# GpSimd's addition of the scaled sums moved ahead of its pair sum, and the pair sum behind its step's masks

## The chip, the cores and the metric

One Trainium2 chip. The program runs on all 8 of its cores, the same instructions on each with one batch of the input. A time is the device time of the slowest core in microseconds (us). Before the change it is 614.25 us, the median of three runs (613.27 to 615.74).

The engines in this text: TensorE (PE in the profile, PEld its weight loads), VectorE (DVE), ScalarE (ACT), GpSimd (POOL), and SyncE (SP), which issues the transfers here.

## The reference

Two layers of graph attention on x of 2048 nodes by 256 features, with one adjacency matrix for all batches. Cut to what matters here, layer 0 is:

```
h = relu(layernorm(x));  q, k, v = h @ W.T + b, in 4 heads of 64
scores = clip(q . k / 8, -10, 10), and -10 where adj == 0
attn   = softmax(scores) over each chunk of 256 keys by itself
ctx    = sum over the 8 chunks of attn @ v
out    = layernorm(ctx @ Wo.T + bo + h) * gamma + beta
x      = x + out
```

Because each chunk has its own softmax, each chunk's product with the values is divided by its own sum before the eight are added. Layer 1 (a second attention with leaky scores, softmax over all nodes, elu, and the residual) follows and is not touched.

## The kernel before

Layer 0 is worked in eight passes (`it` 0 to 7): four blocks of 512 queries, and for each block two passes with two heads each. A pass has eight steps (`c` 0 to 7), one for each chunk of 256 keys. All engines run the same 64 steps in code order, tied by semaphores, and TensorE's scores run two steps ahead (`LEAD`). In one step:

- TensorE multiplies two tiles of scores for the chunk two steps ahead (`score`, L439), spreads the reciprocals of a chunk seven steps back over the partitions (`broadcast`, L466), and multiplies the present chunk's exponentials with the values (`weigh`, L448). In odd steps it also adds up the sums of two chunks (`total`, L460). Some steps have a side product (queries, the output projection L474, layer 1's projection).
- VectorE clips the two score tiles (`clip`, L690). Between them it scales the product of the chunk seven steps back (`scale`, L712, `LAG = 7`). In the steps that the table `MASKS` names, it then makes a chunk's masks from the adjacency: the bound (L669) and the 0/1 mask (L670, semaphore `m01_made`). In steps 1 and 5 it first makes the reciprocals of the last four chunks' sums: `invert` (L696), and `high_rec` and `low_rec` (L702, L706), which split a reciprocal into two parts. In steps 1, 5 the sums come back from a small transfer (`gather`, L317) and the parts leave by another (`scatter`, L328).
- ScalarE takes the exponential of each clipped tile (L921), saves the product (L929), the sums (L935) and does the bound's second half (L941).
- GpSimd adds the two exponential tiles of the chunk (`pair_up`, L1093), which halves TensorE's work in `total`. It then adds a scaled product into the context (`add`, L1103 for a pass's first, L1106 for the others). In some steps it multiplies gamma (`gain`), takes inverse roots (`root`), adds a bias to a block (`bias`, L1114, step 0 of passes 3, 5, 7, and `shift`, L1120, step 1), or makes a product for layer 1's weights (`layer1_product`, L1129, pass 1).

The adjacency comes in as int32 tiles through two buffers. SyncE issues the tile two ahead when a tile's masks are done (`load_adj`, L286), in one queue with the gathers, the scatters, the stores of finished rows (`store_x1`) and the loads of input rows (`load_xin`, L339).

Of the kernel before, what the change touches and what calls it, by code (L numbers as in the profile page):

```python
# [26 lines left out]
NC = N // CH  # L27
# [44 lines left out]
def sum_values(pe, held, tiles):  # L72

    for jt in tiles:
# [10 lines left out]
NIT0 = NI * KC  # L85
# [5 lines left out]
HC = NC // 2  # L91
# [9 lines left out]
FIRST_MASKS = 4  # L101
FIRST_BOUNDS = (0, 1, 3, 4, 4)
MASKS = ((2, 0, 1, 1, 1, 1, 1, 1), (1, 0, 1, 0, 1, 1, 0, 1),
         (1, 1, 0, 1, 1, 0, 1, 1), (1, 0, 0, 0, 0, 0, 1, 0), (0, 1, 1, 1, 0, 1, 0, 0), (1, 0, 0, 0, 1, 1, 0, 0))


BY_SCALAR = (2 * (NI - 1), 2 * (NI - 1) - 1)
# [3 lines left out]
def stage_layer0(nc, d, held):  # L111
# [120 lines left out]
    for it, counts in enumerate(MASKS):  # L232
        for c, count in enumerate(counts):
            masks[it, c] = range(g, g + count)
            g += count

    def first_masks(b):

        return range(FIRST_BOUNDS[b], FIRST_BOUNDS[b + 1]) if b >= 0 else ()
# [36 lines left out]
    with nc.Block() as block:  # L276

        @block.sync
        def _(sp):
# [71 lines left out]
            for it in range(NIT0):  # L351
                n = it // 2 - 1
                for c in range(NC):
                    if it == 1 and c == 1:

                        sp.wait_ge(v_done, KC * NI)
                        sp.dma_start(bo_row[:, :], d["bo"].partition_broadcast(P)).then_inc(bo_in, 16)
                    hf = (it * NC + c) // HC - 1
                    if hf >= 0 and c % HC == 0:
                        gather(hf)  # L360
                    if hf >= 0 and c % HC == 1:
                        scatter(hf)
                    if it == NIT0 - 2 and c == 2:
                        sp.wait_ge(xin_in, 16 * (NI - 1))
                        load_xin(NI - 1)
                    if it % 2 and it >= 5 and c == 5:
                        store_er(n - 1)
                    if it == NIT0 - 1 and c == 3:

                        sp.wait_ge(edged, NI * NC)  # L370
                        sp.wait_ge(m01_made, NI * NC)
                        sp.dma_start(sel_rows, d["sel_rows"][:, 0:HC, :]).then_inc(rows_in, 16)
                    if it % 2 == 0 and it >= 4 and c == 1:
                        store_x1(n - 1)
                    if it % 2 == 0 and it >= 2 and c == 1:
                        load_xin(n)
                    for g in masks.get((it, c), ()):
                        if g + AS < NI * NC:
                            load_adj(g + AS)
# [267 lines left out]
        def _(dve):  # L647
# [46 lines left out]
            def invert(hf):  # L694
                dve.wait_ge(den_moved, hf * 64 + 64)
                dve.reciprocal(den_t[:, :], den_t[:, :]).then_inc(inverted, 1)  # L696

            def high_rec(hf):
                dve.wait_ge(inverted, hf + 1)
                if hf:  # L700
                    dve.wait_ge(rec_moved, hf * 32)
                dve.tensor_copy(rec_t[:, 0, :], den_t[:, :]).then_inc(rec_hi, 1)  # L702

            def low_rec(hf):
                dve.wait_ge(rec_hi, hf + 1)
                dve.tensor_tensor(rec_t[:, 1, :], den_t[:, :], rec_t[:, 0, :].bitcast(F32),  # L706
                                  ALU.subtract).then_inc(rec_lo, 1)
# [111 lines left out]
            for it in range(NIT0):  # L819
                g0 = it * NC  # L820
                for c in range(NC):
                    g = g0 + c + LEAD
                    for t in range(TPC):
                        if g < NIT0 * NC:
                            if g >= EXS:

                                dve.wait_ge(num_done, g - EXS + 1)
                                dve.wait_ge(summed, g - EXS + 1)
                            clip(g, t)
                        if t == 0:  # L830
                            hf = (g0 + c) // HC - 1
                            if hf >= 0 and c % HC == 1:
                                invert(hf)
                            if g0 + c >= LAG:
                                scale(*divmod(g0 + c - LAG, NC), ps_r[:, :])
                            if hf >= 0 and c % HC == 1:
                                high_rec(hf)
                                low_rec(hf)
                    if it == 1 and c in TERM_STEPS:
                        layer1_sum(*divmod(c - min(TERM_STEPS), KC))  # L840
                    for m, hv in due("residual", it, c):
                        add_residual_h(m, hv, ps_p[:, :].rearrange("p (t f) -> p t f", t=2))
                        statistics(0, m, hv, finish=False)
                    for m, hv in due("add_x", it, c):
                        add_x(m, hv)
                        statistics(1, m, hv, finish=False)
                    for m in masks.get((it, c), ()):
                        mask(m)
# [238 lines left out]
        def _(pool):  # L1087
            def pair_up(g):
                pool.wait_ge(probs, 2 * g + 2)
                if g >= PSS:  # L1090

                    pool.wait_ge(den_done, (g - PSS) // 2 + 1)
                nc.gpsimd.tensor_tensor(pair_sum[:, g % PSS], ex[:, g % EXS, 0], ex[:, g % EXS, 1],  # L1093
                                        ALU.add).then_inc(summed, 1)

            def add(it, c):

                pool.wait_ge(scaled, it * NC + c + 1)
                dst = ctx_of(it)
                if c == 1:  # L1100
                    if it >= 3:
                        pool.wait_ge(y_proj, 2 * ((it - 3) // 2 + 1))
                    nc.gpsimd.tensor_tensor(dst, num_slot(it, 0), num_slot(it, 1), ALU.add).then_inc(added, 1)  # L1103
                else:
                    pool.wait_ge(added, it * (NC - 1) + c - 1)
                    nc.gpsimd.tensor_tensor(dst, dst, num_slot(it, c), ALU.add).then_inc(added, 1)  # L1106
# [54 lines left out]
            for it in range(NIT0):  # L1161
                for c in range(NC):
                    g = it * NC + c + LEAD
                    if g < PAIRED:
                        pair_up(g)
                    for m, hv in due("gain", it, c):
                        gain(m, hv)
                    old_it, old_c = divmod(it * NC + c - LAG, NC)
                    if old_it >= 0 and old_c:
                        add(old_it, old_c)  # L1170
                    if it == 1 and c + 1 in TERM_STEPS:
                        layer1_product(*divmod(c + 1 - min(TERM_STEPS), KC))
                    for m, hv in due("root", it, c):
                        root(0, m, hv)
                    for m, hv in due("root1", it, c):
                        root(1, m, hv)
                    if it % 2 and it >= 3 and c < 2:
                        (bias, shift)[c](it // 2 - 1)
# [486 lines left out]
```

## Time and profile before

| | us |
|---|---|
| median of three runs | 614.25 |
| the profiled execution | 618.28 |
| span of its slowest core (5), first to last instruction | 616.1 |
| spans of its eight cores | 606.3 to 616.1 |
| busy on core 5: TensorE | 571.0 (93%) |
| VectorE | 507.2 (82%) |
| ScalarE | 322.4 (52%) |
| GpSimd | 284.8 (46%) |
| mean of one: clip (L690), exponential (L921), pair sum (L1093), add (L1106), scale (L712) | 1.218, 1.058, 2.418, 1.343, 0.667 |
| TensorE, from an even step's first score to the next step's, core 5, and from an odd one's | 147.58 - 143.59 = 4.0, and 152.44 - 147.58 = 4.9 |
| first exponential of the steps: core 4, the other cores | 53.6, and 48.7 to 51.2 |
| VectorE's waits for gathers, on each core, in 10 or 11 steps | 11.7 to 13.0 |

The profiled execution's own time is 2.2 us over its slowest core's span. Its eight cores lie 10 us apart, and the time is that of the slowest, so it matters on which core something happens. The share of busy time is an average over a first part (to about 50 us), the 64 steps (to about 390 us), a transition, and layer 1 (from about 427 us), where GpSimd is almost idle.

### The profile page before, as it was taken

To read this page: it belongs to the slowest core of one execution; us is meant where nothing else is said; L and a number is where in the kernel's file an instruction comes from. 1 tells how busy PE (TensorE), PEld (TensorE's weight loads), DVE (VectorE), ACT (ScalarE), POOL (GpSimd) and SP (SyncE) were. 2 spreads that over 40 slices of the span, in tenths; PEclk is the share of its full clock that TensorE was granted. 3 is DMA by queue.
4 is the path that set the end of the run, shared out by engine and by line. 5 is a ranking of instruction groups with operands and counts; after the bars stand their busy time and mean duration, and the time that the engine had idled before them with its cause. 6 is when DMAs were issued, how large, how long until landed. Compare 5 with 4: busy or idle time off the path is not lost. (4 is left out here: it accounts for less than half of the span.)

```text
span 616.1 us, 10335 instructions; the slowest of 8 cores (606.3 to 616.1 us)
## 1 busy us (share of the span) xinstructions
PE 571.0 (93%) x3854; PEld 213.9 (35%) x3854; DVE 507.2 (82%) x659; ACT 322.4 (52%) x563; POOL 284.8 (46%) x188
## 2 busy tenths in 40 slices
PE   3999999899899997999999999787999999999975
PEld 2662223223233233333233333364333333323311
DVE  4549988888998898667995577794999999999994
ACT  2546877567684766764867666326991201201201
POOL 1204456777688887567888669920000200200201
PEclk9999999989999999899999999999999999999998
DMA  7831333223230024210012000311620011020011
GB/s 201 179 103 35 103 116 74 69 70 106 72 93 15 4 56 124 68 36 4 5 43 66 3 22 3 139 36 35 141 68 1 1 39 32 1 68 3 2 34 35
DMA packets 34682, 35.46 MB, mean 58 GB/s; under 512 B 8888, under 2 KB 25144, under 8 KB 34632
## 3 DMA queue, kind: packets, MB, share of 16 engines
q1 hardware_dynamic: 34632, 34.79, 20.3%
q8 instruction: 31, 0.51, 0.3%
q14 instruction: 19, 0.16, 0.1%
HBM read 29.82 MB, written 4.23 MB: 55 GB/s over the span
## 5 line engine op out<-in xcount | busy, mean ns | idle before, releaser
L1093 POOL TENSOR_TENSOR pair_sum<-ex 128x1024 f32<-128x1024 f32 x63 | 152.3, 2418 | 109.4 <-ACT ex L921 109.4
L690 DVE SCALAR_TENSOR_TENSOR ex<-ps_s,mask_log 128x1024 f32<-128x1024 f32 x128 | 155.0, 1218 | 42.4 <-PE ps_s L439 41.9
L921 ACT ACTIVATE ex<-ex 128x1024 f32<-128x1024 f32 x128 | 135.4, 1058 | 78.1 <-DVE ex L690 77.8
L439 PE MATMUL ps_s<-qT,kT 64*128 64x512 f32 x512 | 143.4, 630 | 12.4 <-DVE ex L690 12.1
L448 PE MATMUL ps_n<-ex,vt 128*32 128x512 f32 x1024 | 125.4, 608 | 0.0
L1307 PE MATMUL ps_n<-pr,hT 128*32 128x512 f32 x1024 | 122.4, 594 | 1.7 <-DVE pr L1386 1.0
L1386 DVE SCALAR_TENSOR_TENSOR pr<-rho,tau,m 128x1024 f32<-128x1024 f32 x96 | 120.8, 1325 | 0.0
L1569 POOL TENSOR_TENSOR fill<-whall,einv 128x512 f32<-128x512 f32 x8 | 14.0, 1764 | 168.7 <-DVE einv L1410 168.7
L439 PEld LDWEIGHTS ps_s<-qT,kT 64*128 64x128 f32 x512 | 51.3, 188 | 78.0 <-DVE ex L690 37.6
L1320 PE MATMUL ps_d<-pr,vrep 128*32 128x512 f32 x480 | 62.3, 593 | 4.5 <-DVE pr L1386 4.5
L1106 POOL TENSOR_TENSOR ctx<-ctx,num 128x512 f32<-128x512 f32 x44 | 59.1, 1343 | 0.3
L1307 PEld LDWEIGHTS ps_n<-pr,hT 128*32 128x32 f32 x1024 | 33.6, 110 | 72.2 <-issue 58.9
L448 PEld LDWEIGHTS ps_n<-ex,vt 128*32 128x32 f32 x1024 | 27.0, 110 | 88.6 <-issue 83.6
L929 ACT COPY num<-ps_n 128x512 f32<-128x512 f32 x64 | 37.3, 583 | 24.0 <-PE ps_n L448 20.4
L466 PE MATMUL ps_r<-rec,sel 64*128 64x512 f32 x57 | 43.8, 768 | 0.9 <-DMA rec<-rec_t 0.9
L712 DVE TENSOR_TENSOR num<-ps_r,num 128x512 f32<-128x512 f32 x59 | 39.4, 667 | 3.0 <-PE ps_r L466 1.7
L1386 DVE SCALAR_TENSOR_TENSOR pr<-pair_sum,tau,m 128x1024 f32<-128x1024 f32 (+1 forms) x34 | 38.7, 1212 | 1.4 <-PEq L276 0.9
L941 ACT ACTIVATE mask_log<-mask_log,minus_lim 128x1024 int8<-128x1024 int8 x32 | 36.3, 1141 | 3.6 <-DVE mask_log L669 3.6
L669 DVE TENSOR_SCALAR mask_log<-adjt 128x1024 int8<-128x1024 int32 x32 | 31.0, 968 | 3.1 <-DMA adjt<-in_adjT 3.1
L460 PE MATMUL bank<-pair_sum,onehot 128*32 128x512 f32 x252 | 33.3, 592 | 0.0
L670 DVE TENSOR_SCALAR m<-adjt 128x1024 int8<-128x1024 int32 x32 | 31.6, 987 | 0.0
L1320 PEld LDWEIGHTS ps_d<-pr,vrep 128*32 128x32 f32 x480 | 15.9, 110 | 41.1 <-issue 26.8
(170 smaller groups left out, 536.0 us busy)
## 6 DMA issues: line engine op xcount, KB each, us to landing
adjt<-in_adjT SPq DMA_DIRECT2D x32, 512.0 KB, 4.2
ex<-in_x SPq DMA_DIRECT2D x4, 512.0 KB, 9.2
kT<-s_er SPq DMA_DIRECT2D x1, 2048.0 KB, 10.2
rho<-s_er SPq DMA_DIRECT2D x2, 1024.0 KB, 10.8
xo<-s_x SPq DMA_DIRECT2D x4, 512.0 KB, 9.5
out<-eb SPq DMA_DIRECT2D x8, 256.0 KB, 2.3
xin<-in_x SPq DMA_DIRECT2D x3, 512.0 KB, 4.8
s_x<-y SPq DMA_DIRECT2D x3, 512.0 KB, 3.3
```

What stands on the lines that cost most here:

```text
L439: mm = pe.matmul(ps_s[:, t, h, :], kT[half(h), it % 2, jt * P:(jt + 1) * P], qT[half(h), it % 2, :], start=True, stop=True)
L448: mm = pe.matmul(ps_n[e:e + QUARTER, :], vt[:, it % 2, c * TPC + t, e:e + QUARTER], ex[:, (it * NC + c) % EXS, t, e // DH, :], start=(t == ...
L466: pe.matmul(dst, sel[:, g % 2 * 2 + g % HC // 2, :], rec[:, g // HC % 2, :], start=True, stop=True).then_inc(spread, 1)
L690: dve.scalar_tensor_tensor(out=ex[:, g % EXS, t, :, :], in0=ps_s[:, t, :, :], scalar=-LIM, in1=mask_log[:, it // KC % 2, c * TPC + t, :].u ...
L712: dve.tensor_tensor(num_slot(it, c), src, num_slot(it, c), ALU.mult).then_inc(scaled, 1)
L921: nc.scalar.activation(e, e, ACT.Exp).then_inc(probs, 1)
L929: nc.scalar.copy(num_slot(it, c), ps_n[:, :]).then_inc(num_saved, 1)
L1093: nc.gpsimd.tensor_tensor(pair_sum[:, g % PSS], ex[:, g % EXS, 0], ex[:, g % EXS, 1], ALU.add).then_inc(summed, 1)
L1106: nc.gpsimd.tensor_tensor(dst, dst, num_slot(it, c), ALU.add).then_inc(added, 1)
L1307: mm = pe.matmul(ps_n[e:e + QUARTER, t % 2, a, :], vq(jt, t % KC * PH + hh)[:, o:o + QUARTER], pr[:, step % PRS, hh, part(a)], start=(jt = ...
L1320: mm = pe.matmul(ps_d[q:q + 32, t % 2, :], factor(jt, t % KC * PH + hh), pr[:, step % PRS, hh, part(a)], start=(jt == 0), stop=(jt == NT - ...
L1386: dve.scalar_tensor_tensor(out=pr[:, step % PRS, hh, i], in0=rho[t][:, hh, i], scalar=tau[:, jt, h:h + 1], in1=m01[:, jt, first + i.start: ...
```

## The change

Four edits. On GpSimd, `add` stands ahead of `pair_up` in each step, and `pair_up` waits, in a step that makes masks, until VectorE has made them. On VectorE, the two small instructions behind a reciprocal stand ahead of `scale`. In the table of masks, two tiles of pass 4 move from steps 2 and 6 to steps 3 and 7, and one of pass 5 from step 0 to step 1. On SyncE, the load of input rows moves from step 1 to step 2 of passes 2, 4 and 6, and the last block's from step 2 to step 3 of pass 6.

```diff
-         ... (1, 0, 0, 0, 0, 0, 1, 0), (0, 1, 1, 1, 0, 1, 0, 0), (1, 0, 0, 0, 1, 1, 0, 0))
+         ... (1, 0, 0, 0, 0, 0, 1, 0), (0, 1, 0, 1, 0, 1, 0, 1), (0, 1, 0, 0, 1, 1, 0, 0))
...
+    def masks_through(it, c):
+        return FIRST_MASKS + sum(len(m) for key, m in masks.items() if key <= (it, c))
...
-                    if it == NIT0 - 2 and c == 2:
+                    if it == NIT0 - 2 and c == 3:
                         sp.wait_ge(xin_in, 16 * (NI - 1))
                         load_xin(NI - 1)
...
-                    if it % 2 == 0 and it >= 2 and c == 1:
+                    if it % 2 == 0 and it >= 2 and c == 2:
                         load_xin(n)
...
                                 invert(hf)
+                                high_rec(hf)
+                                low_rec(hf)
                             if g0 + c >= LAG:
                                 scale(*divmod(g0 + c - LAG, NC), ps_r[:, :])
-                            if hf >= 0 and c % HC == 1:
-                                high_rec(hf)
-                                low_rec(hf)
...
+                    old_it, old_c = divmod(it * NC + c - LAG, NC)
+                    if old_it >= 0 and old_c:
+                        add(old_it, old_c)
                     if g < PAIRED:
+                        if masks.get((it, c)):
+                            pool.wait_ge(m01_made, masks_through(it, c))
                         pair_up(g)
                     for m, hv in due("gain", it, c):
                         gain(m, hv)
-                    old_it, old_c = divmod(it * NC + c - LAG, NC)
-                    if old_it >= 0 and old_c:
-                        add(old_it, old_c)
```

GpSimd's row at the start of pass 3 (steps 0 to 2) before: `pair_sum` is the pair sum, `ctx` the addition into the context, `hb` the bias and `xin` the shift.

```order
L1093 TENSOR_TENSOR pair_sum<-ex 128x1024 [waits a_den,a_probs] x2
L1103 TENSOR_TENSOR ctx<-num 128x512 [waits a_scaled]
L1114 TENSOR_TENSOR hb<-hb,bv 128x1024 [waits a_hbr,a_bo]
L1093 TENSOR_TENSOR pair_sum<-ex 128x1024 [waits a_den,a_probs]
L1106 TENSOR_TENSOR ctx<-ctx,num 128x512 [waits a_added,a_scaled]
L1120 TENSOR_TENSOR xin<-xin,beta 128x1024 [waits a_hbr,a_bl]
```

The same place in the changed kernel.

```order
L1106 TENSOR_TENSOR ctx<-num 128x512 [waits a_scaled]
L1096 TENSOR_TENSOR pair_sum<-ex 128x1024 [waits a_den,a_probs,m01_made]
L1117 TENSOR_TENSOR hb<-hb,bv 128x1024 [waits a_hbr,a_bo]
L1109 TENSOR_TENSOR ctx<-ctx,num 128x512 [waits a_added,a_scaled]
L1096 TENSOR_TENSOR pair_sum<-ex 128x1024 [waits a_den,a_probs]
```

The addition now comes first in each step, and the bias follows the pair sum of step 0 directly. The pair sum of step 0, a step with masks, waits for `m01_made` as well.

VectorE's row at step 1 of a pass before: `ex` is a clip, `den_t` the reciprocal, `num` the scale, `rec_t` the two parts.

```order
L690 SCALAR_TENSOR_TENSOR ex<-ps_s,mask_log 128x1024
L696 RECIPROCAL den_t<-den_t 128x32
L712 TENSOR_TENSOR num<-ps_r,num 128x512
L702 CAST rec_t<-den_t 128x32
L706 TENSOR_TENSOR rec_t<-den_t,rec_t 128x32
L690 SCALAR_TENSOR_TENSOR ex<-ps_s,mask_log 128x1024 x2
```

In the changed kernel.

```order
L694 SCALAR_TENSOR_TENSOR ex<-ps_s,mask_log 128x1024
L700 RECIPROCAL den_t<-den_t 128x32
L706 CAST rec_t<-den_t 128x32
L710 TENSOR_TENSOR rec_t<-den_t,rec_t 128x32
L716 TENSOR_TENSOR num<-ps_r,num 128x512
L694 SCALAR_TENSOR_TENSOR ex<-ps_s,mask_log 128x1024 x2
```

The two parts go out before the scale, which now stands directly ahead of the second clip.

## Rows read from the trace of the kernel before

**Rows 1.** Cores: span, and mean granted TensorE clock as a share.
```profile
core 1: 612.2 us, clock 0.990
...
core 4: 610.2 us, clock 0.991
core 5: 616.1 us, clock 0.989
```

**Rows 2.** Windows, core 5: stretch, length, busy us of each engine, clock, transfers.
```profile
56.00:400.00 344.00, 327.37 (x1985) 113.19 (x1978) 277.96 (x347) 230.02 (x320) 254.95 (x154) 0.99 0.20 59
```

**Rows 3.** Waits of PE, 56 to 400 us, core 1 (first row), core 4: total, times, longest.
```profile
PE ps_s L439 <- DVE ex L690: 8.1, 10, 1.8
...
PE ps_s L439 <- DVE ex L690: 7.0, 9, 1.8
...
PE side_bank L474 <- DVE y L726: 1.9, 3, 0.8
PE ps_r L466 <- DMA rec<-rec_t: 0.8, 1, 0.8
```

**Rows 4.** Timeline, PE, core 4: start, length, instruction, [idle before, releaser].
```profile
123.73 1.13 PE L439 MATMUL ps_s<-qT,kT 64*128 64x512 f32 x4 [1.78 <-DVE ex L690]
125.96 1.13 PE L439 MATMUL ps_s<-qT,kT 64*128 64x512 f32 x4 [0.91 <-DVE ex L690]
165.09 1.13 PE L439 MATMUL ps_s<-qT,kT 64*128 64x512 f32 x4 [1.13 <-DVE ex L690]
...
208.12 1.13 PE L439 MATMUL ps_s<-qT,kT 64*128 64x512 f32 x4 [0.69 <-DVE ex L690]
```

**Rows 5.** Timeline, core 5, pass 1, steps 4 and 5.
```profile
115.16 2.87 POOL L1093 TENSOR_TENSOR pair_sum<-ex 128x1024 f32<-128x1024 f32 x1 [0.42 <-ACT ex L921]
...
115.71 2.87 DVE L670 TENSOR_SCALAR m<-adjt 128x1024 int8<-128x1024 int32 x1
...
118.50 1.21 DVE L690 SCALAR_TENSOR_TENSOR ex<-ps_s,mask_log 128x1024 f32<-128x1024 f32 x1
...
119.86 1.13 PE L439 MATMUL ps_s<-qT,kT 64*128 64x512 f32 x4 [1.76 <-DVE ex L690]
```

**Rows 6.** Line L670, core 5: duration ns, minimum, median and maximum.
```profile
L670 DVE TENSOR_SCALAR m<-adjt x32: 674/686/2869, 25.4 to 301.2; 128x1024 int8<-128x1024 int32 x32
```

**Rows 7.** Timeline, core 5: a clip beside a pair sum.
```profile
166.76 2.38 POOL L1093 TENSOR_TENSOR pair_sum<-ex 128x1024 f32<-128x1024 f32 x1 [2.64 <-ACT ex L921]
...
167.24 1.22 DVE L690 SCALAR_TENSOR_TENSOR ex<-ps_s,mask_log 128x1024 f32<-128x1024 f32 x1
```

**Rows 8.** Timeline, DVE, core 5: reciprocals of three steps.
```profile
79.72 0.35 DVE L696 RECIPROCAL den_t<-den_t 128x32 f32<-128x32 f32 x1 [1.94 <-DMA den_t<-den_rows]
...
80.50 1.23 DVE L690 SCALAR_TENSOR_TENSOR ex<-ps_s,mask_log 128x1024 f32<-128x1024 f32 x1
...
119.64 0.34 DVE L696 RECIPROCAL den_t<-den_t 128x32 f32<-128x32 f32 x1
...
120.81 1.23 DVE L690 SCALAR_TENSOR_TENSOR ex<-ps_s,mask_log 128x1024 f32<-128x1024 f32 x1
...
183.92 2.29 DVE L706 TENSOR_TENSOR rec_t<-den_t,rec_t 128x32 fp32r<-128x32 f32 x1
```

**Rows 9.** Timeline, core 5: sums saved, and their reciprocal, pass 3, step 5.
```profile
201.27 0.57 ACT L935 COPY den_rows<-bank 128x512 f32<-128x512 f32 x1
...
205.82 0.35 DVE L696 RECIPROCAL den_t<-den_t 128x32 f32<-128x32 f32 x1 [1.55 <-DMA den_t<-den_rows]
```

**Rows 10.** Timeline, core 5, pass 4: adjacency issues of SyncE, and a mask.
```profile
230.30 15.12 SPq L286 DMA_DIRECT2D adjt<-in_adjT  x3
...
240.71 2.59 DVE L669 TENSOR_SCALAR mask_log<-adjt 128x1024 int8<-128x1024 int32 x1 [3.06 <-DMA adjt<-in_adjT]
```

**Rows 11.** Windows, core 1, then core 4; the number behind POOL's is the granted clock.
```profile
120.00:130.00 10.00, 7.79 (x30) 2.23 (x31) 8.26 (x14) 5.43 (x7) 6.33 (x5) 0.66 0.44 111
...
120.00:130.00 10.00, 7.31 (x50) 2.11 (x42) 9.96 (x13) 5.87 (x7) 7.19 (x5) 1.00 0.32 90
```

More of the change, by code:

```diff
@@ L103 @@
 MASKS = ((2, 0, 1, 1, 1, 1, 1, 1), (1, 0, 1, 0, 1, 1, 0, 1),
-         (1, 1, 0, 1, 1, 0, 1, 1), (1, 0, 0, 0, 0, 0, 1, 0), (0, 1, 1, 1, 0, 1, 0, 0), (1, 0, 0, 0, 1, 1, 0, 0))
+         (1, 1, 0, 1, 1, 0, 1, 1), (1, 0, 0, 0, 0, 0, 1, 0), (0, 1, 0, 1, 0, 1, 0, 1), (0, 1, 0, 0, 1, 1, 0, 0))
 BY_SCALAR = (2 * (NI - 1), 2 * (NI - 1) - 1)
```

## The prediction

> **What bounds the kernel now.** I read the cores first, since the time is that of the slowest [rows 1]. The profiled execution's is core 5, at 616.1 us, with cores 1 and 4 at 612.2 and 610.2. Next the windows [rows 2]: in the 64 steps TensorE is busy 327.37 of 344 us and VectorE 277.96, so TensorE sets the pace and only its gaps can be won. The chain of waits of the page starts in layer 1 and says nothing of the steps, and the change doesn't touch layer 1. Third, the waits of TensorE [rows 3]. I take core 4, because nothing odd happens there. It waits 7.0 us in nine places for a clip, 1.9 us in three places for VectorE's add behind the output projection, and 0.8 us for the reciprocals' transfer, 9.7 us in all. Last the timeline at each gap [rows 4] and what VectorE did just before [rows 5].
>
> Three causes come out.
>
> First, masks beside a pair sum. In pass 1, step 4 the pair sum starts at 115.16, the 0/1 mask at 115.71, and the mask takes 2.87 us [rows 5], where its median is 0.69 [rows 6]. The next clip starts at 118.50, and TensorE has stood 1.76 us. Clips are not slowed by GpSimd: one beside a pair sum takes 1.22 us [rows 7].
>
> Second, the sums' round trip. From the end of ScalarE's copy (201.27 + 0.57 = 201.84) to the reciprocal (205.82) it is 4.0 us, of which VectorE stands 1.55 [rows 9]. TensorE then stands about 0.7 us (at 208.12 on core 4) [rows 4].
>
> Third, events on single cores. On core 5 a mask waited 3.06 us for its adjacency tile [rows 10]. On cores 1, 5 and 6 the clock was halved after the gaps of pass 1: core 1 has 0.66 as its mean from 120 to 130 us, so some 6.8 of these 10 us went at 1.2 instead of 2.4 GHz; core 4, after the same gaps, has 1.00 [rows 4, 11].
>
> **The pair sum behind the masks, the add ahead.** Masks now run beside the add only, whose 1.3 us begin when the scale ends; the clip behind the scale takes 1.2, so the first mask should lose 0.1 to 0.2 us, and the second nothing. In pass 1 the mask of 2.87 us becomes one of 0.69, and the next clip is ready 2.2 us earlier. TensorE's gaps there on core 4 are 1.78 and 0.91. I don't count both gone. Behind them the round trip, now hidden, comes out. It gives a gap of about 0.7 elsewhere, and pass 1 has extra work (layer 1's weights), so I leave 0.9 there: saved 1.8 us. In pass 2 (1.13 at 165.09) VectorE's lateness in steps 3 and 4 also delayed the copy of the sums. With it gone 0.7 is left: saved 0.4. The pair sum itself starts later in a mask step. The second mask ends 2 x 0.69 us and a little behind the clip, where the exponential ends 1.1 us behind it, so 0.4 us late. It is needed a step and more later by `total`, and its cover is about 5 us: cost nothing. If the cover were gone, each late microsecond would be one of TensorE.
>
> The bound of the edit: below, no gain at all (the gaps are the round trip's, 0 us). Above, all 7.0 us of waits for clips on core 4. I take 1.8 + 0.4, plus what follows.
>
> **The parts ahead of the scale.** From reciprocal to second clip there are 1.17 us without collision with the scale between (119.64 to 120.81), and 0.78 without a scale (79.72 to 80.50) [rows 8]. New: 0.78 + 0.6 for the scale = 1.38. That is 0.2 us worse where nothing collides, since the scale used to cover the wait between two dependent small instructions. But the add no longer runs at that time, and it used to hold the parts: the mean over the steps was 1.4 to 1.7, with three of 3.3 to 3.6 in passes 3, 5 and 7, where the bias blocked the second part for 2.29 us [rows 8]. The bias now starts 1.3 us earlier, right behind the pair sum, but blocks parts and scale together, so I count only 0.2 us there. In sum this saves 0.2 us at 208.12. The five waits for clips that have no row of their own in rows 4 make 7.0 - 4.5 = 2.5 us; some 0.7 of it goes. The waits of 1.9 us at the output projection come from the length of the step itself: 0.1. The scatter leaves some 0.8 us earlier: of TensorE's 0.8 us for this transfer [rows 3], 0.7 goes. Bounds of this edit: a loss of 0.2 in each of 14 steps = 2.8 us if all of it reached TensorE; a gain of the 0.8 and the 2.5, 3.3 us. I take 1.7, nearer to the gain, as the gaps with a row are of the collided kind.
>
> The Trainium skill, in "SBUF — State Buffer", section "Who interferes with whom", says that VectorE in a two-port mode, or with two SBUF inputs, and GpSimd take one port pair by turns, that the first to issue holds it for its whole instruction, and that the other waits in full. The mask of 2.87 us agrees. Its second half speaks against this change: an add that issues just ahead of a mask costs that mask all of its 1.3 us. What it makes of the time is the second rival below.
>
> **The table of masks and the loads.** On core 5 the tile of the late mask was issued from 230.30 on, behind the load of input rows, and waited for at 240.71 [rows 10]. The load now goes behind it, and the mask comes two steps later. On core 5 this takes away 3.5 us (the wait and what followed it); on core 4, which didn't wait, nothing. The input rows are first read in step 4: landing some 5 us after issue, they have the time of two steps.
>
> **Sum.** Core 4: 1.8 + 0.4 + 0.2 + 0.7 + 0.1 + 0.7 = 3.9, so 610.2 - 3.9 = 606.3 us. Core 1 had besides 8.1 - 7.0 = 1.1 us more of waits for clips [rows 3] and 6.8 us at half clock (3.4 us lost), both consequences of mask collisions: 612.2 - 3.9 - 1.1 - 3.4 = 603.8. Core 5 loses the same and the 3.5: 616.1 - 3.9 - 1.1 - 3.4 - 3.5 = 604.2. The slowest is then core 4, whose steps merely began 3 us later than most. Around the span lie 618.28 - 616.1 = 2.2 us: 608.5 us. That the median of the runs before is 614.25 fits cores like core 1 (612.2 + 2.2 = 614.4), so the gain against the median is 5.8 us.
>
> **Rivals.** No change: the gaps are the round trip's, so that only a third of the 3.9 is won, and a core loses its clock as core 1 did. Then 612.2 - 1.3 + 2.2 = 613.1 us. For it speaks that VectorE stands for the gathers in ten or eleven steps on each core, which the change does not shorten. Against it that the two largest gaps begin with a mask.
>
> Half of it: one core still falls to half clock, and it may be any, with the gains in place. 606.3 + 2.2 + 3.4 = 611.9 if it is core 4, less if another. Against: fewer gaps before the fall.
>
> Slower: the add lands on the masks. Where mask steps follow each other and VectorE is late, the delayed pair sum (2.4 us) ends 0.65 us behind the next scale; the add then starts late, holds the first mask, and this mask delays the next pair sum. From pass 1 on there are 20 mask steps. If each lost 1.28 us where it now loses 2 x 0.34, that is 12 us for VectorE, and if all of it reached TensorE, 610.2 + 12 + 2.2 = 624; half gives 618. It decides once VectorE is more than about 0.9 us late at the second clip. By the lengths of the steps (4.0 us of TensorE in an even one, 4.9 in an odd one; VectorE with masks 2 x 1.14 + 0.6 + 2 x 0.62, each without the 0.07 us in which it overlaps the next, = 4.1) the lateness stays near 0.4, so I hold it unlikely.
>
> **How the numbers follow.** The forecast, with its unknowns (606 to 611), 0.58. Half clock on a late core or part of the gain only (611 to 613) 0.15, no change 0.14, slower 0.13. A change under 0.5% (3.1 us) cannot be told from none; so faster means under 611.2, same up to 617.3. Faster: 0.58 and 0.07 of the half case, 0.65. Slower is 0.12 and the rest, 0.23, the same. Range 604 to 615.5: below, two thirds more of core 4's gaps gone, above, the no-change case with some of the third.
>
> **What would show it.** Masks near 0.7 us each with none of 2.9 beside a pair sum; the first of a step up to 0.9. No wait at 240 for an adjacency tile. TensorE's waits for clips on a quiet core near 4 instead of 7.0 us. From reciprocal to second clip 1.4 us in most steps. No half clock between 120 and 130 us. I am wrong if the masks stay above 1 us because adds hold them, if new waits of GpSimd for masks delay `total`, or if cores still end 612 or later with the gaps gone.

## The result, and the profile after

The changed kernel takes 606.94 us (median of four runs, 606.28 to 608.07) against 613.76 us for the kernel before (four runs, 611.88 to 615.74): a ratio of 0.989, 95% interval 0.9869 to 0.9911. The forecast was 608.5 us, so it came out 1.6 us better than forecast. The total was close, but the experiments below show that the sum behind it put the gain on the wrong edits. A few single runs below were 2 to 11% longer, most of them with a lower clock on the cores of one die; the ratios are of means without those runs, so they can differ a little from the ratios of the medians.

The cores first. Columns: span from first to last instruction, and mean granted TensorE clock.

```profile
core 0: 602.8 us, clock 0.998
core 1: 603.4 us, clock 0.994
...
core 5: 601.8 us, clock 0.996
core 6: 604.0 us, clock 0.994
core 7: 601.7 us, clock 0.998
```

Before, the eight spans lay from 606.3 to 616.1 us and cores 1, 4 and 5 were at 612.2, 610.2 and 616.1 [rows 1]. Now all eight are within 2.3 us, and the profile's slowest core is core 6.

I took the length of the 64 steps on each core, from one fixed clip at their start to the reciprocal of the whole row of sums behind them (`den_rows`, L857 after). Before it is 329.3 to 329.4 us on cores 0, 2, 3, 4 and 7, 333.6 on cores 1 and 6, and 339.2 on core 5. Cores 1 and 6 spent 6.8 us of it at half clock and core 5 10.2 (1.2 of 2.4 GHz, from the granted clock of each stretch). After it is 326.2 to 326.4 us on all eight, with no time at half clock. So two things happened: a core that kept its clock before needs 3.0 us less, and cores 1, 5 and 6 no longer fall behind. With the 4.3 us by which cores 1 and 6 were behind, that is 7.3 us, against the 6.8 by which the medians differ. This splits up one profiled execution of each kernel, so its second part is less certain than its first. The transition takes 33.9 us in the mean against 34.4 before, and layer 1 kept its length (189.3 to 189.7 us).

TensorE's waits from 56 to 400 us on core 0, after (engine, tile, line, releaser: total, times, longest):

```profile
PE ps_s L443 <- DVE ex L694: 3.0, 7, 0.7
PE side_bank L478 <- DVE y L730: 2.1, 3, 0.8
PE ps_r L605 <- DVE den_rows L857: 1.6, 1, 1.6
...
PE ps_r L470 <- DVE num L716: 0.9, 1, 0.9
```

The waits for clips, 7.0 us in nine places on core 4 and 8.1 in ten on core 1 before [rows 3], are 3.0 in seven. The wait for the reciprocals' transfer (0.8 us) is not in this list any more. The last row is new: TensorE waits for the scale, which now stands behind the two parts. (L605 comes behind the steps; its wait was 2.2 to 2.4 us before.)

Pass 1 on core 6, the place that answers to rows 4 and 5. Timeline, start, length, instruction, and in brackets the idle time before it:

```profile
116.68 2.39 POOL L1096 TENSOR_TENSOR pair_sum<-ex 128x1024 f32<-128x1024 f32 x1 [1.23 <-DVE m L674]
...
118.05 1.06 DVE L706 CAST rec_t<-den_t 128x32 fp32r<-128x32 f32 x1
119.01 0.74 POOL L1132 TENSOR_TENSOR hb<-waug,xin 128x256 f32<-128x256 f32 x1
119.14 0.66 DVE L710 TENSOR_TENSOR rec_t<-den_t,rec_t 128x32 fp32r<-128x32 f32 x1
119.72 0.68 DVE L716 TENSOR_TENSOR num<-ps_r,num 128x512 f32<-128x512 f32 x1
...
120.55 0.46 PE L470 MATMUL ps_r<-rec,sel 64*128 64x512 f32 x1 [0.91 <-DVE num L716]
...
121.59 1.13 PE L443 MATMUL ps_s<-qT,kT 64*128 64x512 f32 x4 [0.58 <-DVE ex L694]
```

The pair sum waited for the second mask, and no mask runs beside it. It still meets something: the first part of the reciprocal, a cast of 128x32 numbers, takes 1.06 us and ends as the pair sum does, and the second takes 0.66 and ends with GpSimd's product. The scale is late, and TensorE stands 0.91 and then 0.58 us. Before, the gaps of pass 1 were 1.78 and 0.91 [rows 4].

Pass 1 has a second cause, which the prediction does not name. In its steps 3 to 6 VectorE sums up a product that GpSimd makes for layer 1 (`layer1_product`), and it stood for that product three times. Core 0, before, then after:

```profile
DVE waug L778 <- POOL hb L1129: 3.6, 3, 1.3
```

```profile
DVE waug L782 <- POOL hb L1132: 1.1, 3, 0.4
```

Before, the product comes behind pair sum and add; after, it follows the pair sum directly. On core 0 this wait is 0.4 to 1.6 us in every kernel below with the add ahead, and 3.6 to 4.1 in every one without, so it belongs to the order. What it is worth by itself was not measured.

The masks. Lines L673 and L674 on core 6: duration in ns, minimum, median and maximum.

```profile
L673 DVE TENSOR_SCALAR mask_log<-adjt x32: 672/851/1787, 25.9 to 289.5; 128x1024 int8<-128x1024 int32 x32
...
L674 DVE TENSOR_SCALAR m<-adjt x32: 674/681/1770, 26.5 to 290.2; 128x1024 int8<-128x1024 int32 x32
```

The maximum fell from 2.87 [rows 6] to 1.79 us. What holds a mask now is the add; the same core's timeline in pass 2:

```profile
148.60 1.28 POOL L1109 TENSOR_TENSOR ctx<-ctx,num 128x512 f32<-128x512 f32 x1
148.65 1.79 DVE L673 TENSOR_SCALAR mask_log<-adjt 128x1024 int8<-128x1024 int32 x1
```

The pair sum's own wait costs GpSimd time and hardly anybody else. This is GpSimd's line of waits on core 6. TensorE's weight loads waited three times for a pair sum there, 0.9 us in all, and its matmuls never:

```profile
POOL pair_sum L1096 <- DVE m L674: 34.3, 24, 3.4
```

### The profile page after: what moved, and what is told of

It reads as the page before. It is cut to its first block and busy times, and to the rows that moved or that the text cites. A ratio compares the mean times of both kernels' runs of the same rounds, so it can differ in the third digit from the quotient of the medians.

```text
span 604.0 us, 10336 instructions; the slowest of 8 cores (601.7 to 604.0 us)
## 1 busy us (share of the span) xinstructions
PE 568.0 (94%) x3854; PEld 213.7 (35%) x3854; DVE 500.9 (83%) x659; ACT 322.2 (53%) x563; POOL 282.2 (47%) x188
## 5 line engine op out<-in xcount | busy, mean ns | idle before, releaser
L1096 POOL TENSOR_TENSOR pair_sum<-ex 128x1024 f32<-128x1024 f32 x63 | 149.7, 2377 | 87.4 <-ACT ex L924 53.0
L443 PE MATMUL ps_s<-qT,kT 64*128 64x512 f32 x512 | 141.1, 620 | 4.0 <-DVE ex L694 3.6
L452 PE MATMUL ps_n<-ex,vt 128*32 128x512 f32 x1024 | 123.1, 598 | 0.0
L932 ACT COPY num<-ps_n 128x512 f32<-128x512 f32 x64 | 37.2, 582 | 19.3 <-PE ps_n L452 18.5
L673 DVE TENSOR_SCALAR mask_log<-adjt 128x1024 int8<-128x1024 int32 x32 | 31.5, 984 | 0.0
L1532 ACT ACTIVATE eb<-u 128x512 f32<-128x512 f32 x8 | 5.0, 630 | 42.1 <-DVE u L1429 42.1
```

Source lines behind the costliest of these rows:

```text
L443: mm = pe.matmul(ps_s[:, t, h, :], kT[half(h), it % 2, jt * P:(jt + 1) * P], qT[half(h), it % 2, :], start=True, stop=True)
L452: mm = pe.matmul(ps_n[e:e + QUARTER, :], vt[:, it % 2, c * TPC + t, e:e + QUARTER], ex[:, (it * NC + c) % EXS, t, e // DH, :], start=(t == ...
L932: nc.scalar.copy(num_slot(it, c), ps_n[:, :]).then_inc(num_saved, 1)
```

## The experiments

All ratios are against the kernel before, run on the same chip. The step lengths and the time at half clock are worked out as above. The theory going in (A) was that the collisions of masks with the pair sum were the main cost, so that the order with the wait would carry most of the gain and the parts 1.7 us.

### The edits one by one

**The add ahead, without the wait.** Only the two statements of GpSimd change places:

```diff
+                    if old_it >= 0 and old_c:
+                        add(old_it, old_c)
                     if g < PAIRED:
                         pair_up(g)
-                    if old_it >= 0 and old_c:
-                        add(old_it, old_c)
```

> The kernel before with the add ahead of the pair sum on GpSimd and nothing else (the pair sum doesn't wait for masks). My theory, that masks must not run beside a pair sum: the first mask now meets the tail of the add (0.15 us or more), the second is issued just before the exponential ends, so most second masks get ahead of the pair sum and some meet it for up to 2.9 us. Part of the gain, 610 us (ratio 0.994). Rival, that the order alone does it since the add no longer follows the pair sum into the next step: 607.5 (0.990). Rival, that only the wait matters: 613.8 (1.000).

Measured: 618.42 us, ratio 1.0075 (1.0053 to 1.0098), slower than every expectation. Every core spent 3.4 to 10.2 us of its steps at half clock; before, five of eight spent none. Timeline of core 0, pass 1:

```profile
114.36 2.82 POOL L1093 TENSOR_TENSOR pair_sum<-ex 128x1024 f32<-128x1024 f32 x1
114.87 2.86 DVE L670 TENSOR_SCALAR m<-adjt 128x1024 int8<-128x1024 int32 x1
...
119.01 1.13 PE L439 MATMUL ps_s<-qT,kT 64*128 64x512 f32 x4 [2.04 <-DVE ex L690]
...
119.75 1.26 POOL L1106 TENSOR_TENSOR ctx<-ctx,num 128x512 f32<-128x512 f32 x1 [1.44 <-DVE num L712]
119.79 1.27 DVE L706 TENSOR_TENSOR rec_t<-den_t,rec_t 128x32 fp32r<-128x32 f32 x1
```

The mask is held as before, and there is a new collision. The add starts the moment the scale ends, and in the old order of VectorE the second part of the reciprocal starts some 0.15 us later. It is held for the whole add, 1.27 us instead of 0.19.

**The wait alone.** `pool.wait_ge(m01_made, masks_through(it, c))` ahead of the pair sum in mask steps, the add behind it as before.

> The kernel before with the pair sum waiting for its step's masks, and the add still behind it. My theory: no mask meets a pair sum; the add, behind a pair sum that starts later, runs into the next step's masks by up to 0.8 us where two mask steps follow each other. 609 us (0.992), the masks' mean under 0.85 us. Rival, that the order is needed: the add is so late that first masks wait 1.3 us and VectorE wins nothing, 613 (0.999).

Measured: 612.17 us, 0.9974 (0.9955 to 0.9993). A gain of 0.3%, where 0.8% was expected; the mean of the masks on core 0 from 56 us on is 0.87 us, against 0.95 before and the 0.85 expected. Every core had 3.4 or 6.8 us at half clock.

**Both.** Order and wait, no change on VectorE and none of the table.

> Both edits on GpSimd (add ahead, pair sum behind the masks), parts, table and loads as before. My theory: nearly the whole gain, 607.5 us (0.990), quiet cores' 64 steps 326.5 us long against 329.3, no half clock behind pass 1's gaps. Rival, that the parts or the table carry a third or more of the gain: 609.5 or more (0.993).

Measured: 614.6 us, 1.0007 (0.9982 to 1.0033): no gain where 6 us were expected. The theory that these two carry the gain falls here. Core 0, pass 2:

```profile
157.63 1.26 POOL L1110 TENSOR_TENSOR ctx<-ctx,num 128x512 f32<-128x512 f32 x1 [0.31 <-DVE num L716]
157.67 1.27 DVE L710 TENSOR_TENSOR rec_t<-den_t,rec_t 128x32 fp32r<-128x32 f32 x1
158.87 2.34 DVE L694 SCALAR_TENSOR_TENSOR ex<-ps_s,mask_log 128x1024 f32<-128x1024 f32 x2
...
160.13 2.08 PE L443 MATMUL ps_s<-qT,kT 64*128 64x512 f32 x4 [1.89 <-DVE ex L694]
```

The 1.1 us that the part loses is in the gap of 1.89 that TensorE stands; it was 1.13 before [rows 4].

**The parts alone.** VectorE's parts ahead of the scale, GpSimd as before:

```diff
+                                high_rec(hf)
+                                low_rec(hf)
                             if g0 + c >= LAG:
                                 scale(*divmod(g0 + c - LAG, NC), ps_r[:, :])
-                            if hf >= 0 and c % HC == 1:
-                                high_rec(hf)
-                                low_rec(hf)
```

> The kernel before with the two parts of the reciprocals ahead of the scale and nothing else. My theory: 0.2 us worse where nothing collides, better where the add used to hold the cast; in all no change, 613.5 us (1.000), between 612.5 and 615. Rival of my sum (1.7 us together with the add's move): 612 (0.997). In the steps where the bias blocks the second part the scale now waits too.

Measured: 621.54 us, 1.0138 (1.0101 to 1.0174), far outside what any theory gave. The 64 steps take 340.6 or 340.7 us on cores 0 to 3. That is 11 us more than before on a core that kept its clock, and 7 more than on one with 6.8 us at half clock, which these four had as well. Core 0, pass 1:

```profile
117.60 2.37 POOL L1092 TENSOR_TENSOR pair_sum<-ex 128x1024 f32<-128x1024 f32 x1
...
118.01 2.52 DVE L669 TENSOR_SCALAR mask_log<-adjt 128x1024 int8<-128x1024 int32 x1
...
119.94 1.71 POOL L1105 TENSOR_TENSOR ctx<-ctx,num 128x512 f32<-128x512 f32 x1
120.45 1.75 DVE L670 TENSOR_SCALAR m<-adjt 128x1024 int8<-128x1024 int32 x1
...
123.47 1.47 PE L439 MATMUL ps_s<-qT,kT 64*128 64x512 f32 x3 [3.41 <-DVE ex L690]
```

Both masks of one step are held, 2.52 and 1.75 us, and TensorE stands 3.41 us. It waits 9.9 us for clips here where it was 6.8 before on core 0, and for the scale as well, 3.8 us in five places. The scale is late because the add, still behind the pair sum, now holds the first part. Its duration, minimum, median and maximum in ns, core 0:

```profile
L702 DVE CAST rec_t<-den_t x15: 181/834/1194, 80.4 to 384.8; 128x32 fp32r<-128x32 f32 x15
```

Before, the median was 378 ns: the part started later and met only the add's end. Now the add holds it 0.68 to 1.19 us in 13 of 15 places. Two small instructions moved by half a microsecond shift everything behind them on VectorE, and what they then meet on GpSimd is worth more than they are.

**The table and the loads alone.** The rows of passes 4 and 5 of `MASKS`, and `load_xin` one step later.

> The kernel before with the new table of masks and the later loads of input rows, and nothing else. My theory: quiet cores unchanged (64 steps in 329.3 us); the wait of a mask for its adjacency tile in pass 4 is gone on every core, so the slowest core loses this event only. Since cores 1 and 6 were at 612 without it, 613 us (0.999). Rival, that this event sets most runs' time: 610.5 (0.995).

Measured: 613.75 us beside 613.7, 0.9999 (0.9987 to 1.0012), as expected. The wait of 3.06 us for an adjacency tile [rows 10] does not appear in that profile, on any core.

### The edits two by two

After these it was open what makes the gain, if no edit does. Each of the next three leaves one edit out of the changed kernel.

**Without the parts** (order, wait, table; the scale ahead of the parts again).

> The changed kernel with the two parts of the reciprocals back behind the scale. In the changed kernel's pass 1, step 5, the pair sum and the product hold the cast and the second part, and the scale behind them makes TensorE stand 0.91 us. My theory: this gap goes and up to 0.2 us in each uncollided step, but the add, now starting at the scale's end, holds the parts for up to 1.3 us in every step 1 and 5, which lies ahead of the second clip: in sum worse by 2 us, 609 us (0.992). Rival, that the parts' place is worth nothing: 607 (0.989).

Measured: 613.78 us, 1.0000 (0.9975 to 1.0026), where 609 was expected. It agrees with the ratio of order and wait alone, and shows again that the table adds nothing that can be measured to them. Granted clock, core 0 of this kernel, then of the changed one; columns as in rows 2:

```profile
120.00:130.00 10.00, 8.24 (x45) 2.45 (x49) 9.02 (x12) 5.84 (x7) 8.06 (x6) 0.83 0.23 74
```

```profile
120.00:130.00 10.00, 9.31 (x59) 2.81 (x60) 9.68 (x13) 7.28 (x9) 7.84 (x5) 1.00 0.21 59
```

Behind TensorE's gap of 1.77 us at 121.8 the mean clock is 0.83; in the changed kernel, with 0.94 and 0.57 us in its place, it is 1.00. Every core of the kernel without the parts had 3.4 or 6.8 us at half clock, and its 64 steps took 330.2 to 333.8 us. The one core of "both" that kept its clock took 329.4, the length of before.

**Without the wait** (order, parts, table).

> The changed kernel without the pair sum's wait for its step's masks. By the seven runs so far no single edit gains and the pair add-ahead with wait gains nothing without the parts. Theory A (the three edits hold each other up, and without the wait the second mask meets the pair sum again): 611 us, ratio 0.995, masks with maxima of 2.5 us or more again. Theory B (the parts ahead of the scale and the add behind it are the whole gain, the wait is idle): 607 us, 0.989.

Measured: 611.14 us, 0.9947 (0.9927 to 0.9967). Theory A of this run held: without the wait the second masks meet the pair sum again, with a maximum of 2.86 us on core 0, and the wait is worth half a per cent.

**Without the order** (wait, parts, table; the add behind the pair sum).

> The changed kernel with the add behind the pair sum, as before. Theory A: pair sum and add of a step end late, lie beside the next step's cast and second part, and hold them; the scale behind the parts and the clip behind it come late, as with the parts alone (1.014): 616 us, 1.003 or more, from reciprocal to second clip above 2.0 us in the mean. Theory B (only the wait was missing to the parts): 608 us, 0.991.

Measured: 618.36 us, 1.0065 (1.0043 to 1.0087), as its theory A said (1.003 or more). Core 0's waits of TensorE:

```profile
PE ps_r L470 <- DVE num L716: 5.0, 5, 2.1
PE ps_s L443 <- DVE ex L694: 4.1, 7, 0.7
PE side_bank L478 <- DVE y L730: 2.7, 3, 1.4
```

The waits for clips are nearly as low as after the whole change. But the add behind the pair sum runs where the parts now stand. As with the parts alone it holds the first part in 13 of 15 places (0.69 to 1.21 us), and TensorE waits for the scale behind them up to 2.1 us.

Together, with the table taken as nothing (it was measured alone and beside order and wait; the full change was not run without it):

| order | wait | parts | ratio |
|---|---|---|---|
| - | - | - | 1 |
| x | - | - | 1.0075 |
| - | x | - | 0.9974 |
| - | - | x | 1.0138 |
| x | x | - | 1.0007 (with the table 1.0000) |
| x | - | x | 0.9947 |
| - | x | x | 1.0065 |
| x | x | x | 0.9890 |

The single ratios multiplied give 1.0188, so one would have expected a kernel 1.9% slower; it is 1.1% faster. The mechanism shows in the second part of the reciprocal, minimum, median and maximum in ns on core 0. The kernel before, the add ahead, order with wait, and order with parts:

```profile
L706 DVE TENSOR_TENSOR rec_t<-den_t,rec_t x15: 192/193/2304, 81.7 to 375.7; 128x32 fp32r<-128x32 f32 x15
```

```profile
L706 DVE TENSOR_TENSOR rec_t<-den_t,rec_t x15: 191/1273/1292, 79.2 to 378.9; 128x32 fp32r<-128x32 f32 x15
```

```profile
L710 DVE TENSOR_TENSOR rec_t<-den_t,rec_t x15: 192/1204/1289, 79.3 to 375.3; 128x32 fp32r<-128x32 f32 x15
```

```profile
L710 DVE TENSOR_TENSOR rec_t<-den_t,rec_t x15: 191/192/193, 80.9 to 374.2; 128x32 fp32r<-128x32 f32 x15
```

With the add at the scale's end, the second part is held in most of its 15 places when it stands behind the scale, and never when it stands ahead. (The first part is still held there in passes 3, 5 and 7, for 1.8 to 2.2 us, by the bias.) The other way round, an add behind the pair sum holds the first part when it stands ahead of the scale, as the parts alone showed (834 ns). The three edits are one: the order takes the add away from the end of the pair sum, the parts leave the place that the add then takes, and the wait keeps the pair sum off the masks. That an instruction of VectorE is held for one of GpSimd's is a thing of who comes first: the Trainium skill, "SBUF — State Buffer", section "Who interferes with whom", says that issue order, not the shape of the operation, decides who blocks, and the trace agrees: with the order alone the add starts at 119.75 and the part, 0.04 us later, takes 1.27 us, and the medians of one and the same instruction are 193 and 1273 ns.

### The changed kernel again, and versions beyond it

**The same kernel a second time.**

> The changed kernel once more, beside the others on the same chip, so that e6_no_parts and v1_behind are compared with it there: 607 us (0.989). If the gain were a matter of the chip or the day, the ratio would be above 0.993.

Measured: 606.74 us, 0.9885 (0.9867 to 0.9903). Step lengths 326.2 to 326.4 us on six cores; two had 3.4 us at half clock and took 327.5 and 327.7. So the change makes the half clock rarer and does not exclude it.

**The reciprocals' work behind the second clip.** If its place is what matters, one free of the chain to the clip should be better still, as nobody waits there for the gather.

```diff
                             if g0 + c >= LAG:
                                 scale(*divmod(g0 + c - LAG, NC), ps_r[:, :])
...
+                    if hf >= 0 and c % HC == 1:
+                        invert(hf)
+                        high_rec(hf)
+                        low_rec(hf)
```

> The changed kernel with the reciprocal and both parts behind the second clip of steps 1 and 5, so that neither scale nor clip waits for the sums' round trip. If the round trip makes TensorE's gaps of 0.67, 0.58, 0.36, 0.30, 0.37 us and that of pass 1 (0.92 and 0.57), they go, and 64 steps take 2 to 3.5 us less: 604 us (0.984). Rival, that the parts' transfer is then late for the spread two steps on, so that TensorE waits for it instead: 607 to 609 (0.990).

Measured: 608.92 us, 0.9915 (0.9893 to 0.9938): the rival's value. VectorE's wait for gathers went from 8.5 to 0.7 us on core 0, and two cores, which kept their clock, did their steps in 325.0 and 325.3 us. Six others had 3.4 or 6.8 us at half clock, and on all six a stretch of it began between 372.9 and 376.7 us, at the gap shown here. At the end of the steps, where only one step is left for the transfer, the parts are too late (core 5):

```profile
368.42 1.28 POOL L1109 TENSOR_TENSOR ctx<-ctx,num 128x512 f32<-128x512 f32 x1
368.45 1.29 DVE L706 CAST rec_t<-den_t 128x32 fp32r<-128x32 f32 x1
...
369.71 1.29 POOL L1128 TENSOR_TENSOR y<-y,gamma 128x512 f32<-128x512 f32 x1
369.77 1.28 DVE L710 TENSOR_TENSOR rec_t<-den_t,rec_t 128x32 fp32r<-128x32 f32 x1
...
374.09 0.49 PE L470 MATMUL ps_r<-rec,sel 64*128 64x512 f32 x1 [2.96 <-DMA rec<-rec_t]
```

**Mixed.** The last reciprocal ahead of the scale, the others behind the second clip, and two tiles of the table one step later, one each in passes 1 and 2 (the rows shown are those of passes 0 to 2, on two lines in the code).

```diff
-         (2, 0, 1, 1, 1, 1, 1, 1), (1, 0, 1, 0, 1, 1, 0, 1), (1, 1, 0, 1, 1, 0, 1, 1)
+         (2, 0, 1, 1, 1, 1, 1, 1), (1, 0, 1, 0, 1, 0, 1, 1), (1, 0, 1, 1, 1, 0, 1, 1)
...
-                            if hf >= 0 and c % HC == 1:
+                            if hf == HALVES - 2 and c % HC == 1:
...
+                    if 0 <= hf < HALVES - 2 and c % HC == 1:
+                        invert(hf)
+                        high_rec(hf)
+                        low_rec(hf)
```

> The changed kernel with reciprocal and parts behind the second clip in all steps 1 and 5 but the last one of pass 7, whose stand as in the changed kernel; and two mask tiles moved from steps with reciprocals to the next (pass 1, step 5 to 6, pass 2, step 1 to 2). The 2.8 us of TensorE's wait for the last transfer should be back to 0.3, and the 1.1 us in pass 1 partly gone: 64 steps in 323 us against 326.3, 604 us, 0.984, if half clock stays as in the changed kernel. Rival: with fewer waits the clock still halves on some core, as in 6 of 8 cores of the version with all parts behind the clip, 607 us, 0.989.

Measured: 606.13 us, 0.9874 (0.9851 to 0.9896), the same as the changed kernel within the intervals, and near the rival's value. Seven of eight cores had 3.4 or 6.8 us at half clock; the one that kept its clock did its steps in 323.7 us, where the theory had 323. The wait at 374 is gone; this one came instead (core 5, pass 1, step 5, in which the new table makes no masks):

```profile
120.78 2.37 POOL L1100 TENSOR_TENSOR pair_sum<-ex 128x1024 f32<-128x1024 f32 x1
120.90 2.30 DVE L710 TENSOR_TENSOR rec_t<-den_t,rec_t 128x32 fp32r<-128x32 f32 x1
...
124.72 1.13 PE L443 MATMUL ps_s<-qT,kT 64*128 64x512 f32 x4 [2.04 <-DVE ex L694]
```

A step without masks has a pair sum that waits for nothing, and it took the part instead.

**Masks back into that step.** The mixed kernel with the table of the changed one, except that pass 1 makes its tile of step 4 in step 3. Rows of passes 1 and 2, against the mixed kernel:

```diff
-         (1, 0, 1, 0, 1, 0, 1, 1), (1, 0, 1, 1, 1, 0, 1, 1)
+         (1, 0, 1, 1, 0, 1, 0, 1), (1, 1, 0, 1, 1, 0, 1, 1)
```

> v2_mixed with one mask tile of pass 1 moved one step earlier, so that step 5 makes masks again and step 4 makes none. In v2_mixed step 5 of pass 1 had no masks, so its pair sum waited for nothing, started at 120.78 us on core 5 and held the second part of the reciprocal for 2.30 us, and TensorE stood 2.04 us. Theory A: what the pair sum meets decides; with a mask in step 5 it starts later, the part takes some 0.2 us, TensorE stands at most 0.5 us there, the 64 steps take about 323 us on most cores and the kernel 604.5 us (ratio 0.985). Rival B: the shorter wait there goes, but stretches at half clock, as v1_behind and v2_mixed had on seven of eight cores, keep the 64 steps at 325 to 326.5 us and the kernel at 606 us (0.987). Rival C: step 4 without masks takes the same wait of 2 us, and the ratio stays at 0.987 to 0.989.

Measured: 603.6 us, 0.9829 (0.9808 to 0.985), the lowest of all; its interval lies wholly below that of the changed kernel. The same place on core 5:

```profile
116.91 1.27 POOL L1113 TENSOR_TENSOR ctx<-ctx,num 128x512 f32<-128x512 f32 x1
117.02 1.21 DVE L710 TENSOR_TENSOR rec_t<-den_t,rec_t 128x32 fp32r<-128x32 f32 x1
...
119.08 0.68 DVE L674 TENSOR_SCALAR m<-adjt 128x1024 int8<-128x1024 int32 x1
...
119.84 2.36 POOL L1100 TENSOR_TENSOR pair_sum<-ex 128x1024 f32<-128x1024 f32 x1 [1.66 <-DVE m L674]
...
120.95 1.13 PE L443 MATMUL ps_s<-qT,kT 64*128 64x512 f32 x4 [0.66 <-DVE ex L694]
```

The pair sum waits for the mask again, and TensorE's gap is 0.66 instead of 2.04 us. Theory A had the step lengths right (322.6 to 322.9 us on all eight cores, forecast 323, none at half clock), with two sizes off: the part is held by the add for 1.21 us where 0.2 was expected, and the gap is 0.66 where at most 0.5 was. The row of pass 2 changed with it, so the 0.45% against the mixed kernel are not all this one gap's.

## Why the prediction was right, and where it was wrong

**The total.** The forecast was right in sign and within 1.6 us. Its span for core 4 was 606.3 us, and that core measured 603.0. Of the 7.2 us to the 610.2 of before [rows 1], 3.0 are shorter steps. Another 3.6 are only that core 4's steps began late in the one profiled execution of before (the fixed clip at 57.4 us, after at 53.8; that core had also spent 3.4 us at half clock from 28.8 us on, in the first part). Taking the late start as a property of the kernel, by which core 4 became the slowest, was the mistake that made the forecast too high; all cores started between 52.3 and 54.1 us after.

**The sum of 3.9 us.** The steps of an undisturbed core became 3.0 us shorter. Term by term, with the values of cores 0 and 6 after:

- *Pass 1, 2.69 to 0.9, saved 1.8.* Mis-sized: 0.91 and 0.58 are left, 1.5 together, so 1.2 saved. The step missed is that the scale behind the parts would keep TensorE waiting, 0.91 us.
- *Pass 2, 1.13 to 0.7, and 0.69 to 0.5 at 208.* The first became 0.58, the second 0.36: right, and a little better.
- *The other waits for clips, 2.5 to 1.8.* They are 1.5, and all waits for clips together 3.0 us; the forecast was "near 4 instead of 7.0". Right, and better.
- *Output projection, 1.9, saved 0.1.* Not so: 2.1 us. The small term had the wrong sign.
- *The transfer, 0.8 to 0.1.* The wait is not among the waits of core 0: right.

The waits that these terms name fell by some 3.7 us. A wait of 0.3 us for ScalarE's copy (L932) is new, and the 0.4 us that are then left over the 3.0 of the steps have no place in these rows.

**Masks near 0.7 us.** This step failed. I priced the first mask's loss by the add at 0.1 to 0.2 us. At the median it is 0.17 (0.851 against 0.68). But from 56 us on, core 0's 28 first masks have a mean of 1.03, and both masks together went only from 0.95 to 0.93 us. Where VectorE is late, the add's whole length falls on a mask, up to 1.79 us. That is the mechanism of the slower rival (the third in the prediction's list, which its paragraph on the port pair calls the second). It was there and stayed small: no matmul of TensorE waited for a pair sum.

**Each edit's share.** This is the part that was wrong as a way of reckoning. I added up a gain of 2.2 us and more for order and wait and 1.7 for the parts, with a bound of 2.8 us of loss for the latter. The runs give 0.4 us of loss for the former (1.0007, not told from nothing) and some 7.8 us of loss for the latter (621.54 against 613.7). The step that failed is "But the add no longer runs at that time": I used the move of the add as a gain for the parts, and never asked what the add would hold if the parts had not moved. Had I laid the add's new start (the scale's end) against VectorE's old row, where the parts begin there, and the parts' new start against GpSimd's old row, where the add runs there, I would have seen that neither edit can stand without the other. Left out of the full change, the parts cost 1.1%, the order 1.75% and the wait 0.6%.

**From reciprocal to second clip, 1.4 us.** Nine of the fifteen on core 0 of the changed kernel lie between 1.3 and 1.5 us, so most steps were as forecast. The mean, 1.78 us, is almost what it was (1.84). Collisions with a pair sum or a product remain, like the 1.06 above, and so do the three with the bias: 3.41, 2.90 and 3.29 us in passes 3, 5 and 7, against 3.43, 3.33 and 3.67 before. TensorE waited for a clip behind the last of them alone, 0.38 us.

**The table.** Worth nothing, as forecast for a core like 4. For core 5 I counted 3.5 us; its steps were 5.6 us longer than those of cores 1 and 6, with 3.4 us more at half clock behind that wait. That wait comes with the old table, and not in every kernel. Before, core 3 had one of 1.4 us and core 4, of which I had said that it didn't wait, one of 0.2. With the order alone and with order and wait, both on the old table, seven of eight cores had one, up to 2.3 and 2.7 us; with the wait alone one core had 0.2, with the parts alone none did. With the new table there is none on any core of the table alone, of order and wait, of the changed kernel or of its second profile, and none over 0.3 us in the later versions. But no ratio moved: 0.9999 for the table alone, 1.0000 against 1.0007 beside order and wait. What the table is worth inside the full change stays open.

**Half clock.** The consequence held in the first profile. With gaps near 1.78 and 0.91 us TensorE lost its clock on three of eight. With 0.91 and 0.58 none of eight did in the first profile and two in the second. By these profiles more than half of what the median gained is of this kind (3.0 of 6.8 us are the steps of an undisturbed core): the slowest core is less often one that lost its clock. The split is argued from them and was not tested by itself.

**The rival of no change** named the gathers' waits, "which the change does not shorten". They fell from 11.8 to 8.5 us on core 0, since VectorE came to them later or the sums left earlier; I did not separate the two.

## What to carry to other kernels

Where two engines hold each other up, an edit is not priced by the collision it removes: the moved instruction's new start is laid against the other engine's row, and what stands there is the price. Such edits are tried together, and each is left out once; here each alone gave from 0.3% of gain to 1.4% of loss, and the three together 1.1% of gain. And of a kernel on eight cores the length of a stage is read apart from its start, since one late start in one profile says nothing of the kernel.

## What was unexpected of the hardware

- A cast of 128x32 numbers takes 0.18 us alone, and 1.06 to 1.29 us in the rows above beside an instruction of GpSimd; the dependent subtraction 0.19, 1.27 or 2.30 us, the last two being about the length of an add and of a pair sum. The mask's largest loss was 2.2 us (2.87 against 0.69), the subtraction's 2.1. A small instruction loses as much as a large one, so small ones are the worst to have beside GpSimd's.
- The clip took 1.20 to 1.23 us in every one of its places on all cores of all fourteen profiles, and the scale 0.62 to 0.69, whatever GpSimd did. Both read a tile that TensorE wrote. They are what may stand beside the pair sum.
- The pair sum is lengthened too: its median is 2.38 us everywhere, its maximum 2.9 us in the kernels that let it meet masks and 2.4 where it waits for them.
- A stretch at half clock cost more in one kernel than in another. Before, 6.8 us of it went with steps 4.3 us longer (333.6 against 329.3); in the changed kernel's second profile 3.4 us went with 1.2 and 1.3 us.
